# Bucket tables with a bucket on each partition, 16-bit positions, bfloat16 address masks, and a group's sorted rows turned behind the next group's product

### What is the reference?

```python
xn = layernorm(x)                                   # x: 6250 x 256, float32
messages = xn[dst] * edge_weight[:, None]           # 100,000 edges
agg = segment_sum(messages, src, num_segments=6250) # sum of the edges of each source node
h = relu((xn + agg) @ W1 + b1) @ W2 + b2
x = x + h + mix(xn)
x = x + moe(layernorm(x))                           # 16 experts, top 2
```

### Which lines change?

Counts go on after every second step of the rank loop instead of every fourth. The totals of a bucket are brought by one small DMA to a layout with a bucket on each partition (49 partitions by 28 groups), and the sums over buckets become small TensorE products placed in the rank loop. The table of starts and the positions are unsigned 16-bit integers, and the positions lie column by column. The addresses of sorted rows come from bfloat16 masks. The turning of a group's rows (and the second copy) stands behind the product of the next group. The diff is cut to its core.

```diff
-        past_m = [carve(NQ * P)]
...
+        past_m = [carve(NQ * P // 2).bitcast(BF16) for _ in range(2)]
+        LOW = 64
+        KB = LOW + NT + 1
...
+        steps_b = carve(NGRP // 2).bitcast(BF16)
...
-        start = carve(NBG)
-        sort_at = NBG
+        start = carve(NBG // 2).bitcast(U16)
+        sort_at = NBG // 2
+        assert NBG % 2 == 0 and QE * ((GC * P + NT * (QE - 1)) // QE) + GC * P < 1 << 16
...
-        pos = carve(EC)
+        pos = carve(EC // 2).bitcast(U16)
...
-        bg2 = lambda a: a.rearrange("p (g j) -> p g j", g=NGRP)
+        columns = lambda a: a.rearrange("p (j g) -> p j g", g=NGRP)
...
+        first_at, keys_at, bases_at = bank[0][0:NT + 1, 480:480 + NGRP], bank[1][:, 0:NT], bank[1][0:NT, 64:66]
+        sorted_at, steps_at = bank[1][:, 128:128 + NT], bank[1][0:NT + 1, 192:192 + NGRP]
...
+            sp.wait_ge(s_cnt, NR)
+            sp.dma_start(totals[0:NT, :], cnt[0:1, :]).then_inc(s_early, 16)
...
+            def sums(d):
+                if d == 16:
+                    pe.wait_ge(s_clear, 4)
+                    pe.wait_ge(s_consts, 7)
+                    pe.wait_ge(s_small, 1)
+                    pe.matmul(first_at, before[0:NT, 0:NT + 1], quads_b[0:NT, :], start=True, stop=True).then_inc(s_pref, 1)
+                if d == 17:
+                    pe.wait_ge(s_small, 2)
+                    pe.matmul(keys_at, key_wide[0:NT, :], ident[0:NT, 0:NT], start=True, stop=True).then_inc(s_pref, 1)
+                    pe.wait_ge(s_small, 3)
+                    for c, (b0, nb) in enumerate(BANKS):
+                        pe.matmul(bank[2 * c][:, 0:nb * NGRP], ones[0:NT, :], spread[0:NT, b0 * NGRP:(b0 + nb) * NGRP],
+                                  start=True, stop=True).then_inc(s_pref, 1)
+                if d == 19:
+                    pe.wait_ge(s_small, 4)
+                    pe.matmul(bases_at, ahead[0:NT, :], total_one[0:NT, :], start=True, stop=True).then_inc(s_pref, 1)
+                if d == 21:
+                    pe.wait_ge(s_small, 5)
+                    pe.matmul(sorted_at, key_wide[0:NT, :], placed_at[0:NT, :], start=True, stop=True).then_inc(s_pref, 1)
+                    pe.matmul(steps_at, one_less[0:NT + 1, 0:NT + 1], due_b[0:NT + 1, :], start=True, stop=True).then_inc(s_pref, 1)
             differences(1)
             differences(2)
             for d in range(1, GC):
                 add_same(d)
                 if d + 2 < GC:
                     differences(d + 2)
-                if d % 4 == 3:
-                    count(d // 4)
-            for c, (b0, nb) in enumerate(BANKS):
-                at = slice(b0 * NGRP, (b0 + nb) * NGRP)
-                pe.matmul(bank[c][:, 0:nb * NGRP], last_row, cnt[:, at], start=True, stop=True).then_inc(s_pref, 1)
-                pe.matmul(bank[3 + c][:, 0:nb * NGRP], shift_down, cnt[:, at], start=True, stop=True).then_inc(s_pref, 1)
-            for k, a in enumerate((first_quad, quad_step)):
-                for g in range(NGRP):
-                    pe.matmul(bank[0][0:NT + 1, k * NGRP + g:k * NGRP + g + 1], a[0:1, g * (NT + 1):(g + 1) * (NT + 1)],
-                              ones[0:1, 0:1], start=True, stop=True).then_inc(s_pref, 1)
+                if d % 2 == 0 and d <= 2 * NR:
+                    count(d // 2 - 1)
+                sums(d)
+            assert 2 * NR < 16 and 16 * NGRP >= EH
             def sort(r, i):
                 g, p = r * GPR + i, i % 2
                 if looped(r) or r >= 1 or i >= 2:
                     pe.wait_ge(s_qidx, g - 1)
                 for c in range(NQ):
-                    mm = pe.matmul(bank[2 + p][:, c:c + 1], past_m[p][0:NT + 1, c * P:(c + 1) * P], ones[0:NT + 1, 0:1],
+                    mm = pe.matmul(bank[2 + p][:, c:c + 1], past_m[p][0:KB, c * P:(c + 1) * P], steps_b[0:KB, ds(g, 1)],
                                    start=True, stop=True)
                 mm.then_inc(s_qmm, 1)
                 pe.wait_ge(s_mov, g * MOV + MOV)
                     mm = pe.matmul(bank[6 + p][0:NQ * QW, 0:P], moving[p][:, e].rearrange("p c w -> p (c w)"),
                                    row_hot[p][:, e, :], start=e == 0, stop=e == GC - 1)
                 mm.then_inc(s_qmm, 1)
+                if i:
+                    turn(r, i - 1)
+                elif looped(r) or r >= 1:
+                    turn(r - 1, GPR - 1)
+            def turn(r, i):
+                g, p = r * GPR + i, i % 2
+                if looped(r) or r >= 1 or i:
+                    pe.wait_ge(s_qcp, g)
+                    pe.sem_inc(s_apart, 1)
                 pe.wait_ge(s_qx, g + 1)
                 pe.sem_inc(s_apart, 1)
-                pe.transpose(bank[1][:, p * P:p * P + NQ * QW], quads_across,
+                pe.transpose(bank[1][:, p * P:p * P + NQ * QW], quads_across[p],
                              ident[0:NQ * QW, 0:NQ * QW]).then_inc(s_qT, 1)
             def rounds(r):
             rounds(0)
             with pe.Fori(1, NG) as r:
                 rounds(r)
+            turn(NG - 1, GPR - 1)
...
             def copy_quads(r, i):
                 g, p = r * GPR + i, i % 2
-                act.wait_ge(s_qmm, 2 * g + 2)
-                act.activation(quads_across, bank[6 + p][0:NQ * QW, 0:P], ACT.Copy).then_inc(s_qx, 1)
                 act.wait_ge(s_qT, g + 1)
                 if looped(r) or r >= 1:
                     act.wait_ge(s_scat[i], r * (16 * NQ))
                 act.activation(quads[i], bank[1][:, p * P:p * P + NQ * QW], ACT.Copy).then_inc(s_qcp, 1)
+            def copy_across(r, i):
+                g, p = r * GPR + i, i % 2
+                act.wait_ge(s_qmm, 2 * g + 2)
+                act.activation(quads_across[p], bank[6 + p][0:NQ * QW, 0:P], ACT.Copy).then_inc(s_qx, 1)
             def rounds(r):
                 weights(r, 0)
                 if looped(r) or r >= 1:
-                    copy_quads(r - 1, GPR - 1)
+                    copy_across(r - 1, GPR - 1)
+                    copy_quads(r - 1, GPR - 2)
                 norm(r, range(0, GT // 2))
                 weights(r, 1)
-                copy_quads(r, 0)
+                copy_across(r, 0)
+                if looped(r) or r >= 1:
+                    copy_quads(r - 1, GPR - 1)
                 norm(r, range(GT // 2, GT))
                 weights(r, 2)
+                copy_across(r, 1)
+                copy_quads(r, 0)
+                weights(r, 3)
+                copy_across(r, 2)
                 copy_quads(r, 1)
-                weights(r, 3)
-                copy_quads(r, 2)
             act.wait_ge(s_shift, 1)
             rounds(0)
             with act.Fori(1, NG) as r:
                 rounds(r)
+            copy_across(NG - 1, GPR - 1)
+            copy_quads(NG - 1, GPR - 2)
             copy_quads(NG - 1, GPR - 1)
...
+            dve.tensor_copy(upto_b, before[:]).then_inc(s_dve, 1)
+            dve.wait_ge(s_dve, n.add())
+            dve.memset(upto_b[:, 0:1], 1.0).then_inc(s_bkt, 1)
...
+            def then(ins):
+                ins.then_inc(s_dve, 1)
+                dve.wait_ge(s_dve, n.add())
+            kb = slice(0, NT)
+            dve.tensor_copy(due_b[0:KB, :], aside[0:KB, :]).then_inc(s_dve, 1)
+            dve.memset(total_one, 1.0).then_inc(s_dve, 1)
+            dve.memset(bucket_quads[:, NT:NT + 1], 0.0).then_inc(s_dve, 1)
+            dve.memset(first_col, 0.0).then_inc(s_dve, 1)
+            dve.memset(steps_b, 0.0).then_inc(s_dve, 1)
+            dve.tensor_tensor(one_less, ident[:], shift_down, ALU.subtract).then_inc(s_dve, 1)
+            dve.tensor_scalar(not_first, iota_pc[:, 0:1], 1.0, None, ALU.min).then_inc(s_dve, 1)
+            n.add(7)
+            dve.wait_ge(s_early, 32)
+            then(dve.tensor_scalar(totals_i[kb, :], totals[kb, :], float(QE - 1), None, ALU.add))
+            then(dve.tensor_scalar(totals_i[kb, :], totals_i[kb, :], QSHIFT, None, ALU.arith_shift_right))
+            dve.tensor_copy(quads_b[kb, :], totals_i[kb, :]).then_inc(s_small, 1)
+            dve.wait_ge(s_small, 1)
+            then(dve.tensor_tensor_scan(upto_g[kb, :], ones[kb, 0:NGRP], quads_b[kb, :], 0.0, ALU.mult, ALU.add))
+            dve.tensor_copy(total_one[kb, 0:1], upto_g[kb, NGRP - 1:NGRP]).then_inc(s_dve, 1)
+            n.add()
+            then(dve.scalar_tensor_tensor(key_col[kb, :], upto_g[kb, NGRP - 1:NGRP], 64.0, iota_pc[kb, 0:1], ALU.mult, ALU.add))
+            dve.tensor_copy(key_wide[kb, :], key_col[kb, :].to_broadcast([NT, P])).then_inc(s_small, 1)
+            dve.wait_ge(s_pref, 1)
+            dve.tensor_scalar(bucket_fq8[kb, :], first_at[kb, :], float(QE), None, ALU.mult).then_inc(s_dve, 1)
+            dve.tensor_copy(first_col[high, :], first_at).then_inc(s_dve, 1)
+            dve.tensor_copy(first_col[low, :], first_at).then_inc(s_dve, 1)
+            dve.wait_ge(s_dve, n.add(3))
+            dve.tensor_tensor(bg(spread)[kb], ident[kb, 0:NT].unsqueeze(2).to_broadcast([NT, NT, NGRP]),
```

(164 more changed lines are left out.)

8 lines of the change are left out of this document (removed).

### What does the profiler show before the change?

The page is one execution under the profiler, slowest core; times in us unless marked ns, Lnnn a source line. Parts: engine busy times, 40 slices in busy tenths (PEclk is TensorE's granted clock), DMA queues, the critical chain, the costliest instruction groups (busy, mean ns, idle before and its releaser), DMA issues. The chain is left out here.

```text
span 2084.2 us, 43884 instructions
## 1 busy us (share of the span) xinstructions
PE 1814.0 (87%) x12300; PEld 1634.0 (78%) x12300; DVE 1411.1 (68%) x4015; ACT 741.2 (36%) x2167; POOL 1206.1 (58%) x1244
## 2 busy tenths in 40 slices
PE   6306999758889999999999999999977999999986
PEld 4206889657878888888888888878766999999974
DVE  5899788758996777677767776657554555555547
ACT  5806778500101333333333332222222333333347
POOL 1003444477777777777777777777703555555424
PEclk9657999979999999999999999999978999999999
DMA  5000101054444444444444444444425642222248
GB/s 174 0 0 21 39 22 39 22 166 149 137 132 120 129 127 129 130 134 129 128 129 128 130 125 125 123 121 128 120 84 163 208 126 72 72 72 72 69 148 316
DMA packets 130018, 232.33 MB, mean 111 GB/s; under 512 B 25990, under 2 KB 82616, under 8 KB 129703
## 3 DMA queue, kind: packets, MB, share of 16 engines
q0 software_dynamic: 56096, 144.39, 23.8%
q1 hardware_dynamic: 46039, 59.76, 8.8%
q10 hardware_dynamic: 27696, 25.83, 3.9%
HBM read 187.46 MB, written 42.43 MB: 110 GB/s over the span
## 5 line engine op out<-in xcount | busy, mean ns | idle before, releaser
L1337 POOL DMA_INDIRECT lower<-xn_rows,lower x858 | 826.9, 964 | 261.5 <-issue 232.8
L1502 DVE TENSOR_SCALAR lower<-bank,lower 128x128 f32<-128x128 f32 x960 | 347.1, 404 | 69.6 <-issue 53.1
L1362 PE MATMUL bank<-ones,ident 128*128 128x128 f32 x2376 | 322.5, 278 | 23.3 <-DVE xh L1519 17.8
L1362 PEld LDWEIGHTS bank<-ones,ident 128*128 128x128 f32 x2376 | 307.4, 192 | 40.4 <-DVE xh L1519 20.7
L1378 PE MATMUL bank<-lower 128*128 x960 | 292.2, 386 | 19.9 <-SPq L1207 13.1
L1519 DVE TENSOR_TENSOR xh<-xh,bank 128x256 f32 x480 | 199.3, 415 | 158.4 <-PE bank L1379 156.9
L1379 PE MATMUL bank<-lower 128*128 x960 | 287.3, 380 | 0.0
L608 POOL DMA_INDIRECT edge_records_sorted<-lower x112 | 113.2, 1011 | 292.3 <-ACT lower L771 266.7
L2003 DVE TENSOR_SCALAR arena<-bank,b_tile 128x128 f32<-128x128 f32 x456 | 128.4, 345 | 166.4 <-PE bank L1881 166.4
L1881 PEld LDWEIGHTS bank<-arena 128*128 128x128 f32 x1824 | 224.6, 194 | 14.6 <-ACT arena L1936 8.9
L1881 PE MATMUL bank<-arena 128*128 128x128 f32 x1824 | 225.6, 278 | 8.1 <-ACT arena L1936 8.1
(11 more groups left out here) (347 smaller groups left out, 2594.7 us busy)
## 6 DMA issues: line engine op xcount, KB each, us to landing
lower<-xn_rows,lower POOLq DMA_INDIRECT x858
lower<-in_L_ffn_w SPq DMA_DIRECT2D x16, 512.0 KB
upper<-in_L_ffn_w SPq DMA_DIRECT2D x16, 512.0 KB
xn_rows<-xh SPq DMA_DIRECT2D x7, 896.0 KB, 4.1
lower<-xn_rows ACTq DMA_DIRECT2D x49, 128.0 KB
xn_rows<-lower ACTq DMA_DIRECT2D x49, 128.0 KB
x_plus_beta<-lower ACTq DMA_DIRECT2D x49, 128.0 KB
upper<-in_x SPq DMA_DIRECT2D x1, 6144.0 KB
```

What stands on the lines that cost most here:

```text
L1337: pool.indirect_dma_start(edge_rows[:, t % ROUND, :], None, xn_dram, bass.IndirectOffsetOnAxis(source.bitcast(U32)[:, t:t + 1], 0)).then_i ...
L1362: pe.matmul(sums_at(u)[:, 0:P], ident[:], ones[:], start=True, stop=True)
L1502: dve.tensor_scalar(edge_sel[:, (2 * u + h) % ESEL, :], iota_gather, lane[:, at:at + 1], weight_s[:, at:at + 1], ALU.is_equal, ALU.mult).t ...
```

### What were the times without the change?

| what | value |
|---|---|
| time, median of 3 (lowest to highest) | 2090.82 us (2090.57 to 2094.75) |
| the profiled execution's own time; its span | 2086.33 us; 2084.2 us |
| granted TensorE clock, mean over the span | 0.942 of full speed |
| busy: TensorE, VectorE, ScalarE, GpSimd | 87%, 68%, 36%, 58% |
| VectorE starts on the first group of the sorting loop | 161.8 us |
| last product of the sorting loop starts | 399.1 us |

### Faster or slower?

The kernel now needs 4.1% less time.

The changed kernel takes 2004.56 us (median of 4, 2004.05 to 2005.96), the kernel before 2090.7 us (median of 4, 2086.75 to 2094.75): the ratio is 0.9589, 95% interval 0.957 to 0.9608. That is 86 us between medians; the two profiled spans, 2084.2 and 2003.2 us, differ by 81.0 us, since the profiled execution of the kernel before was a quick one (2086.33 us).

What follows compares the result with a forecast made beforehand. The prediction took VectorE's chain up to the sorting loop and TensorE in the loop as bounds; 43 (counts and tables) + 8 (copies) + 18 (loop) + 5 (bucket order) = 74 us, from 2090.8 to 2017 us, range 2001 to 2035.

Steps and rivals of the forecast that it cites:

- That all that is saved there moves the end: Before and in the sorting loop: what is saved in either stretch should move the kernel's end by as much.
- Counts, 12 us earlier in the rank loop: Rank loop: counts placed close together should end some 12 us earlier, part of masks starting 43 us sooner.
- Tables, 40 us to 9: Between last count and first mask: 40 us become about 9; with the earlier counts, masks start near 50 us, 43 us sooner.
- pause worth naming: From the last count to the start of the sorting loop, VectorE was said to have none.
- Copies of 16-bit data at twice the rate: Positions stage, 49 masks and copies: doubled rate saves some 20 us, only 13 count; six chances in ten, counted 8 us.
- ScalarE's row statistics as the next bound: Before the sorting loop: if copies double their rate, statistics bind, ending near 101 us, so only 13 of 20 us count.
- Sorting loop, 0.65 us a group and 18 us: Sorting loop, TensorE: copy wait goes, address products shrink; 1.1 us a group could go, 0.65 counted, times 28, 18 us.
- VectorE and ScalarE need nearly 7 us a group as well: Sorting loop: reason for counting 0.65 of 1.1 us a group; ScalarE needs more where it also normalizes rows.
- Bucket order, 5 us: Sorting loop: the bucket order on VectorE, which held TensorE for 5.36 us, shrinks, saving 5 us.

### Why the prediction of 2017 us was right, and where its terms missed

**Main cause.** The kernel is 86 us faster (2090.7 to 2004.56 us) because two chains ahead of everything else became shorter: VectorE's chain of counts and tables, and TensorE's chain in the sorting loop. By the profiled spans, 81.0 us apart, the sorting loop gave 44.9 us and the counts and tables ahead of it 38.0 (11.3 and 26.7); 5.0 us were given back between the loop and the first load of sorted records.

**That all that is saved there moves the end: right.** The first load of sorted records starts 78.6 us earlier (414.26 to 335.62), and what follows takes 1669.9 and 1667.6 us. With the counts alone put back to every fourth step of the rank loop, the load came 10.1 us and the end 8.9 us later. The new tables were not put back by themselves. But with the turning and the address masks both put back the kernel stayed 47.0 us under the kernel before (2041.35 against 2088.39), and the parts that were left add up to as much by the trace: 11.3 for counts, 26.7 for tables, 1.6 for copies, less 0.9 for ranks, and 8.5 for the bucket order, 47.2 in all.

**Counts, 12 us earlier in the rank loop: right.** The last count ends 11.3 us earlier.

**Tables, 40 us to 9: right in kind, a small miss in size.** They take 12.9 us. Most operations on 49 partitions are short, but VectorE waits 1.95 us for the DMA of the totals and 3.9 us for table products, which TensorE runs partly at its lower clock (0.71 of full speed in this stretch). The first mask starts at 55.6 us, forecast near 50. Nor had VectorE been without "pause worth naming" before: it stood 5.0 us for TensorE at the head of the old tables.

**Copies of 16-bit data at twice the rate, six chances in ten, counted as 8 us: wrong.** The whole stage saved 1.6 us. The median copy of 784 elements went from 1.02 to 0.99 us. Flat copies without a broadcast took 1.09 us each for 16 bits and 1.14 for float32, with their waits. The Trainium skill, in "VectorE: DVE Perf Modes", "What auto-detection actually checks", has the engine run an instruction at twice the rate when all its tensors are 16-bit with unit steps, as far as firmware enables that for the operation. By the condition on the tensors alone the flat copies had to take about half, and they did not. The same page, under "The perf-mode tier table (the rule you actually need)", caps each operation at the highest mode it has a program for; the trace agrees with such a cap, but no run here shows what sets it.

**ScalarE's row statistics as the next bound: not reached.** The forecast had them end near 101 us. They ended at 110.2, because the rank loop on ScalarE stood 6.8 us while TensorE waited for the tables, and VectorE came to them 10.4 us later still (120.6). Had the copies doubled their rate, only some 10 us could have counted, by these two times; that is an estimate.

**Sorting loop, 0.65 us a group and 18 us: the term that missed most.** From TensorE's rows 1.1 us a group could go, and the forecast took 0.65 because "VectorE and ScalarE need nearly 7 us a group as well". Over a round the mean group fell from 8.08 to 6.82 us, by 1.26. Within a round the gap between products went from 1.65 to 0.31 us, by 1.34. In a round of the changed kernel VectorE was busy for 6.65 us a group in the mean and ScalarE for 6.17. In the shortest groups, 6.64 us, VectorE had no idle time left, but it kept up. ScalarE held the product for 0.4 us once a round, where it also normalizes four tiles of rows, 2.8 us in all by the waits. With the turning alone put back the last product ended 21.1 us later, with the float32 address masks alone 14.0, with both 37.5. So the other engines' work was read somewhat too high, and above all it is a floor for the new time of a group: it is not to be subtracted from each saving as long as the period stays above it.

**Bucket order, 5 us: right, but its clock was not counted.** This is the work on VectorE between the first two rounds, which held TensorE. The gap between two products there was 7.5 us, 5.9 over the usual 1.65, and the product behind it took 8.94 us in place of 6.33; both are gone. With three such operations put back the gap grew from 0.31 to 7.97 us and the product took 8.80: 10.1 us together.

**The clock: not forecast.** Summed over all 28 groups, products over 6.33 us cost 7.7 us before and 1.9 after. Two of them stood in the midst of the loop (8.00 us), came back with turning and masks both put back (7.99 and 8.00), and are gone in the changed loop; why these two and no others is open. Around the start of the first, from 242 to 246 us, the granted clock was 0.71. The loop's 44.9 us are 39.0 from gaps, of which 5.9 at the bucket order, and 5.8 from the clock.

**The tail: not forecast.** A group's turning behind the next product delays its scatter, and the last two groups' eight scatters, 1.27 us from start to start, stand behind the last product where four stood before: 13.8 us to the first load, before 8.8. With the turning alone put back it was 8.8 again. So turning and copying later gained 21 us in the loop and kept 16.

In sum the forecast of 74 us was 12 us short of the medians' 86. Loop and bucket order were 21.9 us under (23 against 44.9), the copies 6.4 over, tables and counts 5 over; 5 us in the tail and 0.9 in ranks and constants were not seen, nor 2.4 us after the first load, whose cause stays open. These misses cancelled in part, and the range of 2001 to 2035 held the time partly by that luck. The 5 us by which the medians' difference exceeds the spans' has no place in the traces.

### What carries over to other kernels?

Here one engine set the pace of a loop with double buffers, and nearly all that was taken off its chain came back as time (1.26 of 1.34 us a group), since the other engines' work for one group stayed below the new period. So work out the new period first, and then compare it with that work. Work moved behind the next step of a loop must be paid for once at the end, where the consumer waits for the last step: here 5 of 21 us. Tables that every partition computes alike were cheap to move to one bucket a partition, because the waits for a DMA and for small products (6 of 13 us) were less than the wide operations they replaced (40 us with their waits).

### What did the runs show of the hardware?

- A predicated copy of 784 elements per partition takes 1.02 us with float32 and 0.99 with 16-bit data in the two kernels (medians of 49), a gain of 3%. The mask of the same 784 elements, with one bfloat16 source, takes 0.41 to 0.46 us.
- Four address products took 0.94 to 1.04 us at the full clock with float32 masks (eight loads and eight products of one column) and 0.25 us with bfloat16 ones (four and four; the four loads 0.17 us), though the latter cover 114 partitions and not 50. The Trainium skill, "TensorE: Matmul & The Clock Gate", "Weight-path perf modes — Fast Weight Load (FWL) and DoubleRow", says that loads of 128 columns of weights are quickened except for FP32; the trace agrees in direction, 0.12 us a float32 load and 0.04 a bfloat16 one.
- A gap of 8.0 us, in which TensorE did only one turn and four address products, ended with the granted clock at 0.50, and the next product of 56 passes took 8.80 us in place of 6.33.
